# A dot-product interaction tower: the first chunks' x selected and spread by matmuls, later gathers held back

**Trace summary.** The page is one execution under the profiler, slowest core; times in us unless marked ns, Lnnn a source line. Parts: engine busy times, 40 slices in busy tenths (PEclk is TensorE's granted clock), DMA queues, the critical chain, the costliest instruction groups (busy, mean ns, idle before and its releaser), DMA issues.

```text
span 127.3 us, 1585 instructions; the slowest of 8 cores (121.7 to 127.3 us)
## 1 busy us (share of the span) xinstructions
PE 95.3 (75%) x548; PEld 83.2 (65%) x548; DVE 80.0 (63%) x87; ACT 49.9 (39%) x77; POOL 62.3 (49%) x46
## 2 busy tenths in 40 slices
PE   0000049720296968999999999999999999999794
PEld 0000037500285946799999789998989998899591
DVE  3000339110659998997599877989799948793120
ACT  4100024000446903763459271576684651540111
POOL 0878777870003401169977249599769971000000
PEclk9999999985559999999999999999999999977985
DMA  3797337899993599499493650000000000000000
GB/s 38 207 292 231 28 55 152 145 181 252 404 321 54 190 375 256 115 425 310 58 421 158 188 161 0 0 0 5 0 0 0 0 0 0 5 0 0 0 0 0
DMA packets 9087, 16.00 MB, mean 126 GB/s; under 512 B 5374, under 2 KB 7016, under 8 KB 8376
## 3 DMA queue, kind: packets, MB, share of 16 engines
q1 hardware_dynamic: 5153, 15.55, 41.3%
q10 hardware_dynamic: 3287, 0.20, 1.6%
q0 software_dynamic: 640, 0.16, 1.1%
HBM read 8.98 MB, written 0.16 MB: 72 GB/s over the span
## 4 chain that ended last, share of the span: by engine, by line
PE 60%; another core or an unknown queue 9%; DVE 8%; DMA 8%; ACT 5%; issue 4%; ACTq 4%; DVEq 0%
PE z L660 24%; PE z L670 8%; PE z L671 8%; PE z L688 8%; DMA gathered<-in_tables,rows_sb 6%; DVE products L561 4%; ACTq L320 3%; DVE w_lo L536 2%; PE z L682 2%; PE z L681 2%; ACT highs L463 2%; DVE lows L305 2%; DMA ids_sb<-in_ids_bases 2%; PE shifted L642 1%
## 5 line engine op out<-in xcount | busy, mean ns | idle before, releaser
L561 DVE TENSOR_TENSOR products<-x_spread,xk 128x1024 f32<-128x1024 f32 x40 | 47.2, 1214 | 8.7 <-ACT xk L479 8.7
L305 POOL TENSOR_TENSOR lows<-products,highs 128x1024 fp32r<-128x1024 f32 x15 | 36.0, 2401 | 24.7 <-ACT highs L463 23.7
L660 PE MATMUL z<-products,w_whole 128*128 128x256 f32 x112 | 28.6, 397 | 7.1 <-DVE products L561 7.1
L463 ACT ACTIVATE highs<-products 128x1024 fp32r<-128x1024 f32 x24 | 25.1, 1057 | 15.8 <-DVE products L561 14.3
L660 PEld LDWEIGHTS z<-products,w_whole 128*128 128x128 f32 x112 | 21.3, 199 | 10.1 <-issue 7.4
L670 PE MATMUL z<-highs,w_hi 128*128 128x256 f32 x96 | 26.0, 304 | 1.2 <-ACT highs L463 1.2
L671 PE MATMUL z<-highs,w_lo 128*128 128x256 f32 x96 | 24.4, 288 | 0.0
L408 POOL DMA_INDIRECT gathered<-in_tables,rows_sb x20 | 20.1, 1004 | 7.9 <-issue 5.1
L670 PEld LDWEIGHTS z<-highs,w_hi 128*128 128x128 f32 x96 | 19.1, 198 | 1.8 <-ACT highs L463 1.6
L671 PEld LDWEIGHTS z<-highs,w_lo 128*128 128x128 f32 x96 | 18.9, 197 | 0.2
L660 PE MATMUL z<-products,w_sb 117*128 117x256 f32 x56 | 16.7, 426 | 3.0 <-issue 1.6
(11 more groups left out here) (49 smaller groups left out, 63.5 us busy)
## 6 DMA issues: line engine op xcount, KB each, us to landing
x_spread<-x_spread SPq DMA_DIRECT2D x9, 352.0 KB, 3.5
x_spread<-x_spread SPq DMA_DIRECT2D x9, 256.0 KB, 2.4
x_spread<-x_dram SPq DMA_DIRECT2D x6, 304.0 KB, 5.1
x_spread<-in_w SPq DMA_DIRECT2D x2, 832.0 KB, 6.7
x_spread<-x_dram SPq DMA_DIRECT2D x4, 256.0 KB
x_spread<-in_w_top SPq DMA_DIRECT2D x2, 512.0 KB, 3.8
x_spread<-in_w_parts SPq DMA_DIRECT2D x1, 896.0 KB, 7.2
w_whole<-in_w SPq DMA_DIRECT2D x2, 448.0 KB
```

Source lines behind the costliest of these rows:

```text
L305: return engine.tensor_tensor(lo, u, hi.bitcast(F32), ALU.subtract)
L463: nc.scalar.activation(dst, src, ACT.Copy).then_inc(his_made, 1)
L561: nc.vector.tensor_tensor(product_of(i), spread, x.unsqueeze(1).to_broadcast([n, len(tiles), COLS]), ALU.mult).then_inc(products_made, 1)
L660: last = nc.tensor.matmul(zc, w, product_of(i)[:, k, :], start=(t == 0), stop=(layer == 0 and t == end))
```

**Starting point.**

| what | value |
|---|---|
| time, median of 3 (range) | 130.21 us (129.64 to 130.36) |
| the profiled execution: its time, and the span of its slowest core (7) | 129.33 us, 127.3 us |
| spans of cores 0 to 3; 4 to 7 | 122.5, 121.7, 122.5, 122.4; 124.5, 127.3, 123.2, 127.3 us |
| busy on core 7: PE, DVE, ACT, POOL | 95.3, 80.0, 49.9, 62.3 us |
| PE busy in 27.2 to 34.2 / 34.2 to 50 / 50 to 60 us | 0.02 / 13.12 / 9.81 us |
| PE instructions in 34.2 to 50 / 50 to 60 / 60 to 110 us | 69 / 56 / 328 |
| PE busy in 60 to 110 / 110 to 119 / 119 to 127.3 us | 50.00 / 9.00 / 5.46 us |
| granted TensorE clock in 27.2 to 34.2 / 60 to 110 / 110 to 119 us | 0.52 / 1.00 / 0.81 |
| DMA share of the 16 engines in 24 to 44 / 80 to 119 us | 0.81 / 0.00 |

**Reference program.**

```python
e = jnp.stack([tbl_f[ids[:, f]] for f in range(39)], axis=1)      # [512, 39, 16]
x0 = xk = e
for idx, (W, b) in enumerate(params):                              # W: [39, fields of xk, 128]
    z = relu(jnp.einsum('bhd,bkd,hks->bsd', x0, xk, W) + b[None, :, None])
    if idx != 2:
        xk = z[:, :64, :]; direct.append(z[:, 64:, :])
    else:
        direct.append(z)
z = jnp.sum(jnp.concatenate(direct, axis=1), axis=-1)              # [512, 256]
h = relu(jnp.concatenate([z, dense_ctx], axis=1) @ W_top1 + b_top1)
h = relu(h @ W_top2 + b_top2)
y = h @ W_top3
```

**Modification.**

- Chunk 0 and chunk 1 get their x without copies: VectorE multiplies each gathered block by a mask to 256 columns (`expand`), and five f32 matmuls with a 0/1 selector put the fields on partitions in PSUM (`select_x`).
- Chunk 0 has no `x_spread` and no copy of x in DRAM: in its layers 1 and 2 (`BY_PE`) TensorE makes the spread tiles by matmuls with a 0/1 matrix `fan`, two tiles at a time, in the two PSUM banks that layer 0's shifts use, and VectorE multiplies by halves of a unit. `fan` is written by ScalarE at the start.
- All five units of layers 1 and 2 of chunk 0 are whole f32; of the 24 units that split before, 18 do after. Layer 0's weights are no longer split, and those of layers 1 and 2 are split in four parts each.
- The gathers of chunks 2 and 3 are issued by GpSimd each after the products of a given unit of the sequence (4 to 8, and 10, 12, 14, 16, 18).
- Stores of x go from ScalarE's queue to SP's; the loads of w1 wait for chunk 0's last gather; the order of units and the lags are others.

The core of the diff:

```diff
+SELECTED = 2
...
-LOWS = {(0, 0): "WWWW", (0, 1): "WWWW", (0, 2): "WWWW", (0, 3): "WWWW", (1, 0): "WVPVP", (1, 1): "WPPPP",
-        (1, 2): "WVPPP", (1, 3): "WPVPP", (2, 0): "WPVPP", (2, 1): "WPPPP", (2, 2): "WPVPP", (2, 3): "WVVVV"}
+LOWS = {(0, 0): "WWWW", (0, 1): "WWWW", (0, 2): "WWWW", (0, 3): "WWWW", (1, 0): "WWWWW", (1, 1): "WPPPP",
+        (1, 2): "WVPPP", (1, 3): "WPVPP", (2, 0): "WWWWW", (2, 1): "WPVPP", (2, 2): "WPVVP", (2, 3): "WPVVV"}
...
-SEQUENCE = ("00:0 00:1 00:2 00:3 10:0 10:1 10:2 10:3 01:0 01:1 01:2 01:3 10:4 02:0 02:1 11:0 "
-            "11:1 11:2 20:0 02:2 20:1 02:3 11:3 11:4 20:2 20:3 03:0 20:4 03:1 21:0 21:1 21:2 "
-            "12:0 03:2 12:1 12:2 03:3 12:3 12:4 21:3 13:0 21:4 13:1 22:0 13:2 13:3 22:1 13:4 "
-            "22:2 22:3 22:4 23:0 23:1 23:2 23:3 23:4")
+SEQUENCE = ("00:0 00:1 00:2 00:3 10:0 10:1 10:2 10:3 10:4 01:0 01:1 20:0 01:2 20:1 01:3 02:0 "
+            "02:1 02:2 02:3 11:0 20:2 11:1 11:2 20:3 11:3 12:0 12:1 20:4 11:4 12:2 03:0 12:3 "
+            "12:4 03:1 03:2 21:0 21:1 03:3 22:0 21:2 22:1 21:3 13:0 22:2 13:1 21:4 13:2 13:3 "
+            "13:4 22:3 22:4 23:0 23:1 23:2 23:3 23:4")
...
-DIRECT = 2
-FILLS = [[(2, 3), (3, UNITS)]] + 3 * [[(0, 2), (2, UNITS)]]
+FILLS = [(0, 2), (2, UNITS)]
+BY_PE = {(1, 0), (2, 0)}
+Use = namedtuple("Use", "unit chunk tiles")
+USES = []
+for i, u in enumerate(ORDER):
+    if u.layer == 0 and u.g == 0:
+        USES.append(Use(i, u.chunk, None))
+    if u.layer == 0:
+        USES.append(Use(i, u.chunk, u.tiles))
+    elif (u.layer, u.chunk) in BY_PE:
+        USES += [Use(i, u.chunk, u.tiles[k:k + 2]) for k in range(0, UNIT, 2)]
...
-STORE_BEFORE = {1: PLACE[0, 0, 1], 2: PLACE[1, 0, 3], 3: PLACE[1, 0, 4]}
-COPY_BEFORE = {1: PLACE[1, 0, 2], 2: PLACE[0, 1, 3], 3: PLACE[1, 1, 4]}
-SHIFT_BEFORE = {(1, 0): PLACE[1, 0, 2], (1, 1): PLACE[1, 0, 3], (1, 2): PLACE[0, 1, 1], (1, 3): PLACE[0, 1, 2], (2, 0): PLACE[1, 0, 4], (2, 1): PLACE[1, 0, 4], (2, 2): PLACE[0, 2, 1], (2, 3): PLACE[2, 0, 0], (3, 0): PLACE[1, 1, 4], (3, 1): PLACE[2, 0, 3], (3, 2): PLACE[2, 1, 2], (3, 3): PLACE[1, 2, 0]}
...
+GATHER_AFTER = {2: [4, 5, 6, 7, 8], 3: [10, 12, 14, 16, 18]}
+COPY_BEFORE = {1: PLACE[1, 0, 1], 2: PLACE[0, 2, 0], 3: PLACE[1, 1, 4]}
+X_BEFORE = {1: PLACE[1, 0, 2], 2: PLACE[0, 2, 0], 3: PLACE[1, 1, 4]}
+SELECT_BEFORE = PLACE[1, 0, 0]
+EXPAND_BEFORE = PLACE[1, 0, 0]
+USE_PLACE = []
+for k, use in enumerate(USES):
+    free = USES[k - 2].unit if k >= 2 else 0
+    USE_PLACE.append(max([min(free, use.unit), X_BEFORE.get(use.chunk, 0)] + USE_PLACE[-1:]))
+REPEAT_USE = [USES.index(Use(PLACE[0, c, 0], c, None)) for c in range(CHUNKS)]
+assert all(at <= use.unit for at, use in zip(USE_PLACE, USES))
...
+W_HIGH_BEFORE = {1: [PLACE[1, 0, 0], PLACE[1, 0, 3], PLACE[0, 1, 0], PLACE[0, 1, 3]],
+                 2: [PLACE[1, 0, 4], PLACE[0, 1, 3], PLACE[2, 0, 2], PLACE[1, 2, 0]]}
+W_LOW_BEFORE = {1: [PLACE[1, 0, 2], PLACE[0, 1, 1], PLACE[2, 0, 1], PLACE[0, 1, 3]],
+                 2: [PLACE[2, 0, 0], PLACE[1, 1, 2], PLACE[0, 3, 0], PLACE[0, 3, 0]]}
+TOWER_BEFORE = PLACE[2, 3, 1]
...
-        w0_hi = sb("w0_hi", [R0, L0_TILES, MAPS], F32R)
-        w0_lo = sb("w0_lo", [R0, L0_TILES, MAPS], F32R)
+        fan = sb("fan", [HL, L12_TILES, P], F32R)
...
+            return selected[c] if c < SELECTED else x_twice[0:HL, c, :]
...
-        def copy_first_x(queue, row):
-            for i in range(SLOTS):
-                fields = min(SLOT_FIELDS, FIELDS - SLOT_FIELDS * i)
-                queue.wait_ge(first_gathers[i], 16)
-                queue.dma_start(x_twice[row + SLOT_FIELDS * i:row + SLOT_FIELDS * i + fields, 0, :],
-                                gathered[0:fields * CHUNK_ROWS, 0, i, :]).then_inc(x_twice_in[0], 16)
...
+            sp.wait_ge(first_gathers[SLOTS - 1], 16)
+            sp.dma_start(w_whole[1][:, :, :], w1[:, n:, :]).then_inc(w_whole_in[1], 16)
...
-            copy_first_x(sp, 0)
+            def store_x(c):
+                def store(row, i0, i1, n):
+                    rows = x_dram[c, row * CHUNK_ROWS:row * CHUNK_ROWS + (i1 - i0) * n, :]
+                    sp.dma_start(rows.rearrange("(i p) d -> p i d", p=n), gathered[0:n, c, i0:i1, :]
+                                 ).then_inc(x_stored[c], 16)
+                sp.wait_ge(gathers_done[c], 16 * (SLOTS - 1))
+                store(0, 0, SLOTS - 1, P)
+                sp.wait_ge(last_gathers_done[c], 16)
+                store(SLOT_FIELDS * (SLOTS - 1), SLOTS - 1, SLOTS, LAST_ROWS)
...
-            sp.wait_ge(x_stored[0], 2 * 16)
-            for g in range(DIRECT):
-                t0 = g * UNIT
-                for i in range(2):
-                    rows = bass.AP(x_dram.tensor, (i * PAIRED_TILE + t0) * COLS, [[0, HALF], [1, UNIT * COLS]])
-                    sp.dma_start(x_spread[i * HALF:(i + 1) * HALF, 0, t0:t0 + UNIT, :].rearrange("p t n -> p (t n)"),
-                                 rows).then_inc(x_spread_in[0][g], 16)
-                if g == 0:
-                    seed(0, DIRECT * UNIT)
+            store_x(1)
             sp.dma_start(w_whole[2][:, :, :], w2[:, n:, :]).then_inc(w_whole_in[2], 16)
             sp.wait_ge(x_stored[1], 2 * 16)
-            load_x(1)
-            fill(0)
+            sp.wait_ge(w0_added, 1)
+            sp.wait_ge(x_selected, 1)
+            seed(1)
             sp.dma_start(w_raw[2], w2[:, 0:n, :]).then_inc(w_split_in[2], 16)
-            seed(1, 0)
+            fill(1)
+            store_x(2)
...
+            for c in range(SELECTED):
                 for i in range(SLOTS):
-                    n, done = (P, gathers_done[c]) if i < SLOTS - 1 else (LAST_ROWS, last_gathers_done[c])
-                    if c == 0:
-                        done = first_gathers[i]
-                    nc.gpsimd.indirect_dma_start(
-                        out=gathered[0:n, c, i, :], out_offset=None, in_=tables,
-                        in_offset=bass.IndirectOffsetOnAxis(
-                            ap=rows_sb[0:n, c * SLOTS + i:c * SLOTS + i + 1], axis=0),
-                    ).then_inc(done, 16)
-            for i in SPLITS:
-                if ORDER[i].low == "P":
-                    pool.wait_ge(his_made, his_until(i))
-                    if paired(i):
+                    gather(c, i)
+            for u in range(len(ORDER)):
+                for c, after in GATHER_AFTER.items():
+                    for i, at in enumerate(after):
+                        if at == u:
+                            pool.wait_ge(products_made, u + 1)
+                            gather(c, i)
...
-            copy_first_x(act, LOW_ROW)
-            store_x(0)
+            nc.scalar.activation(mask, consts_sb[:, MASK_AT:SMALL_AT], ACT.Copy).then_inc(mask_ready, 1)
+            field_columns = circle_raw[:, CIRCLE:CIRCLE + REP * (FIELDS - 1)].rearrange(
+                "p (h t r) -> p t h r", h=2, r=REP)[:, :, :, 0].unsqueeze(3).to_broadcast([HL, PAIRED_TILE, 2, HALF])
+            nc.scalar.activation(fan[:, 0:PAIRED_TILE, :].rearrange("p t (h m) -> p t h m", h=2), field_columns, ACT.Copy)
+            nc.scalar.activation(fan[:, PAIRED_TILE, :], circle_raw[:, CIRCLE + R0 - 1:CIRCLE + R0].to_broadcast([HL, P]),
+                                 ACT.Copy).then_inc(fan_ready, 1)
...
+                    if (layer, c) in BY_PE:
+                        first, second = uses_of(i)
+                        x = xk[layer, c].unsqueeze(1).to_broadcast([n, 2, COLS])
+                        dve.wait_ge(uses_made, first + 1)
+                        nc.vector.tensor_tensor(product_of(i)[:, 0:2, :], use_bank(first)[:, :, :], x, ALU.mult
+                                                ).then_inc(halves_made, 1)
+                        dve.wait_ge(uses_made, second + 1)
+                        nc.vector.tensor_tensor(product_of(i)[:, 2:4, :], use_bank(second)[:, :, :], x, ALU.mult
+                                                ).then_inc(products_made, 1)
+                        return
...
+            def expand(c, i0, i1, n):
+                shape = [n, i1 - i0, CHUNK_ROWS, DIM]
+                nc.vector.tensor_tensor(
+                    expanded[c][0:n, i0:i1, :].rearrange("p i (b d) -> p i b d", d=DIM),
+                    gathered[0:n, c, i0:i1, :].unsqueeze(2).to_broadcast(shape),
+                    mask[0:n, :].unsqueeze(1).unsqueeze(3).to_broadcast(shape), ALU.mult).then_inc(x_expanded[c], 1)
...
+            for i in range(SLOTS):
+                dve.wait_ge(first_gathers[i], 16)
+                expand(0, i, i + 1, P if i < SLOTS - 1 else LAST_ROWS)
+            split_x_low(0)
...
+                if i == EXPAND_BEFORE:
+                    dve.wait_ge(gathers_done[1], 16 * (SLOTS - 1))
+                    expand(1, 0, SLOTS - 1, P)
+                    dve.wait_ge(last_gathers_done[1], 16)
+                    expand(1, SLOTS - 1, SLOTS, LAST_ROWS)
...
+            def select_x(c):
+                for i in range(SLOTS):
+                    n = P if i < SLOTS - 1 else LAST_ROWS
```

(122 more changed lines are left out.)

210 lines of the change are left out of this document (91 added, 119 removed).

**Predicted.** TensorE was taken to set the time from about 50 us on, waiting for x before. Core 7's span, 127.3 - 9.8 - 3.5 + 6.2 = 120.2 us, meant 123.1 us, stated as 123.5, range 118 to 129.

**Effect.** Faster: a run takes 4.9% less time than it did.

The changed kernel takes 123.73 us (median of 4, 123.58 to 123.95) where the kernel before took 129.95 (median of 4, 129.64 to 130.36): a ratio of 0.951, with a 95% interval of 0.948 to 0.955. The kernel before, run beside them, gave medians of 130.18, 130.26 and 130.37 us.

What follows compares the result with a forecast made beforehand.

Steps and rivals of the forecast that it cites:

- Layer 0's products near 14 us: Chunk 0's start: mask, selector matmuls, splits, repeat and w0 addition take about 3 us after the 11.1 us gather, against products at 18.56.
- Layer 1's first products near 23 us: Chunk 0, layer 1: first products near 23 us instead of 32.8; the wait for spread x at 30.08 goes too.
- a part might come back: Core 7's layer-0 stall may return in part, so 123.5 us was forecast rather than 123.1.
- Half of the 7 us lost between 33 and 60 us: TensorE from 33 to 60 us: some 7 us lost to waits and a low clock, half expected back (3.5 in the sum).
- 9.2 us are added: Extra TensorE work: 4.7 us of fan matmuls, 2.3 us of whole instead of split tiles, 2.2 us of chunk 1's selection.
- 3 of them in idle time: Perhaps 3 us of the added 9.2 fall into TensorE's early idle time, leaving 6.2 in the sum.
- The strongest way to be slower: Held-back gathers and SP's single ordered queue bring chunk 2's x late at unit 15; end near 133 us; slower had chance 0.10.
- 130.2 + 9.2 - 4.4: Slower case's terms: 9.2 us of added TensorE work paid, with only 4.4 us won by earlier products.
- the sum: Core 7's span: 127.3 - 9.8 - 3.5 + 6.2 = 120.2 us, taken as 123.1 us against the median of 130.21.

**Why the time is right and a reason for it was not.**

The main cause of the measured 6.2 us is that the gathers of chunks 2 and 3 no longer follow in one row behind the first ten. With twenty gathers in a row the waits of PE, DVE and ACT on some cores, mostly of one die, are released late, though what they wait for has ended: on all but one of the cores where it struck xk (the output of chunk 0's layer 0), 2.2 to 5.3 us after the last gather's row in the timeline. This is the hold-up. With all gathers put back up front and nothing else changed the changed kernel takes 135.3 us; with them held back it takes 123.7.

The other parts of the change together (early x, fan, whole units, new order) are worth less, some 1 to 2 us. In the traced executions they moved cores 0 to 3, which were not held up, from 121.7 to 122.5 us of span to 121.0 to 121.5. And the kernel before, with a pause ahead of its later ten gathers and nothing else changed, came to 125.8 us in its best execution (128.3 in the median), 2.1 us above the changed kernel. The other parts also let the gathers wait at little cost: in the kernel before, the gathers held back behind units 3 to 8 made a new wait of 6 us, since ScalarE's in-order stores waited for them; in the changed kernel the stores stand in SP's queue.

The steps of the prediction:

- Layer 0's products near 14 us, 3 us after the last gather. Mis-sized: they start at 15.94. The last product with the mask ends at 10.92, the last selector matmul at 13.90. The five selector matmuls (ten instructions) took 4.37 us at the start, where PE had done nothing before, and 2.16 us when chunk 1 ran them at 22.5 us: 0.44 us an instruction there and 0.22 here, the pace of 1.2 GHz and of 2.4 GHz. That pace is the evidence of the level, for the granted clock is recorded as 1.00 in 9.5 to 13.9 us too. The Trainium skill, "TensorE: Matmul & The Clock Gate", Part 1, says that the throttled clock is the default and activity releases it; the two durations of the same ten instructions agree.
- Layer 1's first products near 23 us: 23.55, right. But of the 9.3 us won on core 7 (32.81 to 23.55), 6.3 were its lag behind core 0 (26.55), which the hold-up made. The prediction took them from the difference of two cores without naming their cause, and feared only that a part might come back.
- Half of the 7 us lost between 33 and 60 us comes back, and 9.2 us are added (4.7 for the fan, 2.3 for whole units, 2.2 for chunk 1's selection), 3 of them in idle time: together 2.7 us. From layer 1's first products to the end of the span it took 94.5 us on core 7 before and takes 98.0 after: 3.5 us. The fan's matmuls take 0.12 us each (four in 0.47) and the selection 2.16 us, as said.
- The strongest way to be slower, near 133 us, was the held-back gathers. (Its own terms, 130.2 + 9.2 - 4.4, make 135.0.) This is the step that failed: they are what made the kernel faster. Their late start cost little: from 27.2 to 60 us PE is busy 32.0 of 32.8 us.
- 123.5 us forecast, 123.73 measured. The number came out because core 7's row showed the hold-up's length, not because its cause was known. Two smaller errors also cancelled: the span came to 121.5 us and not 120.2, but the sum added 2.9 us between span and device time, where the traced executions show 2.0 (129.33 against 127.3) and 2.1 (123.58 against 121.5). Had the change left the gathers up front, the same sum would have given the same 123.5 us, and the chip 135.3.

Ruled out as the cause of the hold-up: chunk 0's spread DMAs (without them 129.9 us and xk at 32 us on one die), DMA volume alone (2.56 MB more with ten gathers up front, and xk still at 21.3 to 23.1 us), and big loads beside the gathers (with all gathers up front and the loads behind them, a DMA share of 0.07 and xk at 32.6 us). The row's length matters: with ten, fifteen and twenty gathers up front the changed kernel takes 123.7, 127.3 and 135.3 us. But the length is not all of it: in the kernel before with a pause, a row of ten behind the first ten still held core 1 up. Open is what in a row of gathers keeps other engines' waits from being released, and why it strikes now one die and now the other, in one and the same kernel too.

**What to carry to other kernels.**

Look at every core's span before the sum: where some cores are 5 us later than others in a kernel whose cores do the same work, lay their timelines side by side to the first row that differs, and look for a wait whose releaser has long ended. Don't let GpSimd issue long rows of gathers only because it is idle; issue what the next chunk needs and tie the rest to progress. Whoever holds a transfer back should first take the waits for it out of the in-order streams of busy engines.

**What was not expected of the hardware.**

- A long row of gathers stops engines whose waits have nothing to do with the gathers. With twenty in a row in the changed kernel, PE, DVE and ACT did nothing from 26 to 32 us: on core 3 at DMA shares of 0.75 to 0.91, and with the big loads put behind the gathers too on core 0 at 0.07 to 0.17. With ten in a row and the others spread out there is no such gap on any core.
- A gather's row in the timeline is not its transfer: rows of 0.94 us stand beside a median of 6.2 us from issue to landing in the kernel before and 2.5 us in the changed one. The Trainium skill, "Perfetto Trace Analysis", section "DMA Instruction — SWDGE (GPSIMD)", says that such a row ends when the descriptors are generated; the trace agrees.
- In the changed kernel the clock fell to half for 3.4 us on seven cores, with PE busy ahead of it (7.00 of 7.00 us in 96 to 103, 1.00 of 1.00 in 104.7 to 105.7 at a granted clock of 1.00). The same seven cores show a first fall earlier, in layer 0 of chunk 0: in 16.9 to 20.3 us the granted clock of core 1 is 0.51, the 1.2 GHz level, while PE is busy 3.40 of 3.40 us, after 1.27 of 3.00 us in 14 to 17. Core 5 was spared both times: it had xk at 21.29 us against 22.56 on core 1, and ended 2.9 us ahead of it. The stretch from 105.7 to 109.1 us of core 1, then of core 5 (us, busy time and instructions of PE, PE's weight loads, DVE, ACT and POOL, granted clock, DMA share, GB/s):

```profile
105.70:109.10 3.40, 3.40 (x18) 3.40 (x18) 3.24 (x4) 0.42 (x1) 0.00 (x0) 0.51 0.00 0
...
105.70:109.10 3.40, 3.40 (x29) 3.35 (x28) 2.21 (x3) 0.42 (x1) 0.00 (x0) 1.00 0.00 0
```

Both rows say that PE is busy for 3.40 us; the granted clocks of 0.51 (the 1.2 GHz level) and 1.00, and 18 instructions against 29, show what the clock took. Why it falls was not tested.
